# Four attention and feed-forward layers on one core: the order of two ScalarE instructions in a slot of the 16-head attention

### What is the reference?

```python
def _L0_xattn_ref(x, y, log_seqs, pad_id, Wq, Wk, Wv, Wo, bo):
    ...
    q = (x @ Wq).reshape(b, -1, H, HD).transpose(0, 2, 1, 3)      # H = 16, HD = 8
    k = (y @ Wk).reshape(b, -1, H, HD).transpose(0, 2, 1, 3)
    v = (y @ Wv).reshape(b, -1, H, HD).transpose(0, 2, 1, 3)
    mask = (log_seqs == pad_id)[:, None, None, :]
    scores = jnp.where(mask, NEG, jnp.einsum('bhqd,bhkd->bhqk', q, k))
    probs = jax.nn.softmax(scores / np.sqrt(HD), axis=-1)
    attn = jnp.einsum('bhqk,bhkd->bhqd', probs, v)
    attn = attn.transpose(0, 2, 1, 3).reshape(b, -1, H * HD)
    return attn @ Wo + bo

x = x + _L0_xattn_ref(_layernorm(x, axis=-1), ctx_1024, itok_BxS2_0_99, 0, ...)
```

### What was edited?

ScalarE's program of a slot had the evacuation of the transposed heads (`heads_T`, pA to aT) before the exponentials; now it has the exponentials before the evacuation. Nothing else differs.

```diff
--- before.py
+++ after.py
@@ -548,10 +548,10 @@
                     attended((t - OE) // TB)
                 if live(t + 10) and t + 10 >= QT:
                     normalise(t + 10)
+                if live(t - UN):
+                    exponentials((t - UN) // TB, (t - UN) % TB)
                 if live(t - HT):
                     heads_T(t - HT)
-                if live(t - UN):
-                    exponentials((t - UN) // TB, (t - UN) % TB)
                 if even(t) and live(t - 2):
                     shifts((t - 2) // TB)
                 if t % QT == 1 and live(t + 7):
```

### What did one profiled run look like?

The page is one execution under the profiler, slowest core; times in us unless marked ns, Lnnn a source line. Parts: engine busy times, 40 slices in busy tenths (PEclk is TensorE's granted clock), DMA queues, the critical chain, the costliest instruction groups (busy, mean ns, idle before and its releaser), DMA issues. The chain is left out here.

```text
span 1747.8 us, 22962 instructions
## 1 busy us (share of the span) xinstructions
PE 1236.1 (71%) x6809; PEld 897.0 (51%) x6809; DVE 1038.8 (59%) x3414; ACT 591.7 (34%) x1121; POOL 261.1 (15%) x237
## 2 busy tenths in 40 slices
PE   3388769999957652304770488599999999857862
PEld 1255559898944452102540355367777777525541
DVE  6478654666548855661134478456555656446868
ACT  1265214444432220001120365234444444335641
POOL 0233000010001000072254232000000000022302
PEclk9589869999975555556885599699999999867995
DMA  7242000000000040002420342000000000014301
GB/s 235 75 119 72 2 0 2 1 1 0 1 1 1 0 160 0 0 30 90 120 63 26 93 113 61 1 1 1 1 1 0 0 1 1 1 42 112 107 7 48
DMA packets 60100, 69.42 MB, mean 40 GB/s; under 512 B 11744, under 2 KB 41696, under 8 KB 59616
## 3 DMA queue, kind: packets, MB, share of 16 engines
q1 hardware_dynamic: 56672, 61.79, 12.3%
q0 software_dynamic: 3328, 6.43, 1.2%
HBM read 44.99 MB, written 23.59 MB: 39 GB/s over the span
## 5 line engine op out<-in xcount | busy, mean ns | idle before, releaser
L568 POOL TENSOR_TENSOR mha_ks<-KS,w_ctx 104x1024 fp32r<-104x1024 f32 (+1 forms) x48 | 90.8, 1892 | 759.9 <-POOLq L99 543.7
L2080 DVE SCALAR_TENSOR_TENSOR tree_hl<-tree_pH,tree_hh 128x512 fp32r<-128x512 f32 x192 | 132.3, 689 | 94.0 <-ACT tree_hh L1977 92.1
L1977 ACT ACTIVATE tree_hh<-tree_pH 128x512 fp32r<-128x512 f32 x192 | 114.6, 597 | 146.4 <-PE tree_pH L1881 146.4
L590 DVE TENSOR_REDUCE mha_nm<-mha_pS 128x16 f32<-128x1024 f32 x96 | 116.9, 1218 | 38.3 <-PE mha_pS L428 38.3
L428 PE MATMUL mha_pS<-mha_ks,mha_qs 96*128 96x256 f32 (+1 forms) x384 | 85.9, 354 | 46.0 <-DVE mha_nm L590 16.0
L1894 PE MATMUL tree_pY<-tree_hh,w2h 128*128 128x512 f32 x192 | 101.0, 526 | 4.3 <-DVE tree_hl L2080 4.2
L1222 ACT ACTIVATE ffn_hid<-ffn_pH,w_ffn 128x512 f32<-128x512 f32 x128 | 85.4, 687 | 54.5 <-PE ffn_pH L1147 53.8
L530 ACT ACTIVATE XH<-mha_pST 128x1024 f32<-128x1024 f32 x96 | 97.9, 1020 | 12.3 <-PE mha_pST L449 12.0
L428 PEld LDWEIGHTS mha_pS<-mha_ks,mha_qs 96*128 96x128 f32 (+1 forms) x384 | 62.9, 225 | 69.1 <-issue 27.1
L1331 DVE SCALAR_TENSOR_TENSOR ffn_acc<-ffn_pE,ffn_wt,ffn_acc 128x128 f32<-128x128 f32 x192 | 54.0, 344 | 70.9 <-PE ffn_pE L1160 70.9
L1160 PEld LDWEIGHTS ffn_pE<-W2R,ffn_hid 128*128 128x128 f32 x768 | 93.8, 193 | 4.4
(11 more groups left out here) (441 smaller groups left out, 2878.1 us busy)
## 6 DMA issues: line engine op xcount, KB each, us to landing
mha_qs<-queries SPq DMA_DIRECT2D x72, 256.0 KB, 4.1
queries<-mha_qh SPq DMA_DIRECT2D x24, 256.0 KB, 2.1
queries<-mha_ql SPq DMA_DIRECT2D x24, 256.0 KB, 2.5
w_tree_full<-in_tree_full_dram SPq DMA_DIRECT2D x1, 4224.0 KB, 13.8
exp_W<-in_L_W_dram SPq DMA_DIRECT2D x32, 128.0 KB, 2.5
slots_in<-route_zero SPq DMA_DIRECT2D x40, 64.0 KB, 1.9
w_rot<-in_rot_dram SPq DMA_DIRECT2D x1, 2307.0 KB, 8.8
X<-in_x_dram SPq DMA_DIRECT2D x8, 256.0 KB, 5.5
```

The lines of the kernel that those rows point to most:

```text
L568: pool.tensor_tensor(ks[b % KB][0:K1, :, :, :], kb, hb, ALU.mult).then_inc(s["k"], 1)
L590: dve.tensor_reduce(nm[:, t, :], pS[:], AX.X, ALU.max, negate=True).then_inc(s["nm"], 1)
L1977: act.activation(hh[k % 2][:], pH[k % 2][:], ACT.Relu).then_inc(s["h"], 1)
L2080: dve.scalar_tensor_tensor(hl[k % 2][:], pH[k % 2][:], 0.0, hh[k % 2][:], ALU.max, ALU.subtract).then_inc(s["lo"], 1)
```

### What were the times without the change?

| | |
|---|---|
| median of 3 runs | 1744.58 us (1744.57 to 1752.91) |
| profiled execution, its own time | 1749.75 us |
| profiled execution, span | 1747.8 us |
| granted TensorE clock, mean | 0.804 |
| TensorE matmuls / weight loads busy | 1236.1 us (71%) / 897.0 us (51%) |
| VectorE busy | 1038.8 us (59%) |
| ScalarE busy | 591.7 us (34%) |
| GpSimd busy | 261.1 us (15%) |
| ScalarE, exponentials (L530) | 96 of 1020 ns, 97.9 us |
| TensorE, transposed scores (L449) | 384 matmuls, 66.2 us |

### What did the forecast say?

No engine was taken as full: TensorE's fixed order and its waits bound the attention calls. Per call +1.8, +0.9, -0.7 and +1.8 make +3.8 us, +11 for three, 10 taken: 1755 us, range 1747 to 1762.

### Did it help?

Run time went up by 0.51%.

| | before | after |
|---|---|---|
| median, 12 runs each, on one chip | 1748.29 us (1744.56 to 1752.91) | 1756.00 us (1752.64 to 1763.15) |
| profiled execution: own time / span | 1749.75 / 1747.8 us | 1754.91 / 1753.0 us |
| granted TensorE clock, mean | 0.804 | 0.816 |
| exponentials: ScalarE idle before them, ended by the transposed scores | 12.0 us, 12 times | 84.8 us, 75 times |
| `tokens` (L466): TensorE idle before it, ended by the heads' evacuation | 2.8 us, 6 times | 37.0 us, 72 times |

The changed kernel is slower, by about half a percent: the ratio of the runs is 1.0051, 95% interval 1.0036 to 1.0066, which is 6 to 12 us. Two further executions of it, outside these 12, took 1754.91 us (the profiled one) and 1749.38 us.

A forecast was written before the change was run, and what follows sets the result against it.

The forecast's parts named there:

- That the swap costs time: Attention calls: `tokens` shares a PSUM bank with the transposed heads, waits for `aT`, begins at 130.66 instead of 130.07.
- 0.6 us for each slot with queries: Three slots a call: everything behind `tokens` follows it on TensorE, then through qh and ql; +1.8 us a call.
- 0.3 for each with x transposes: Three slots a call: `tokens` moves by 0.74 us, some 0.4 falls into the key stack wait; +0.9 us a call.
- 0.1 back in the even slots: Seven even slots a call: the output waits for the shifts' evacuation nT, which comes 0.1 us earlier; -0.7 us a call.
- Other odd slots hide the delay: Odd slots without queries or x transposes: the delay disappears in the wait for GpSimd; no term in the sum.
- The drain: Four slots of 2.14 us become output, scores^T, exponentials, evacuation, tokens in a row, about 2.6; +1.8 us a call.
- 3.8 us a call, 11 in all, 10 taken: Sum of the slot terms over the three attention calls, giving 1755 us; slower by over 0.5% had chance 0.62.
- The strongest way out: If the evacuation did not hold `tokens`, only earlier nT counts, 24 waits by 0.1 us: 1742 us; no separate chance given.

### Why was the prediction right?

**That the swap costs time, because `tokens` waits for the evacuated heads of its own slot.** It held, and it is the main cause. `tokens`, TensorE's transposes of the attention back to tokens (L466), writes the PSUM bank which ScalarE still has to read the transposed heads from (L540). The swap put the exponentials (about 0.9 us of ScalarE) ahead of that read, so TensorE, which goes through its steps in order, stops at `tokens`: 2.8 us in 6 waits became 37.0 us in 72, and the three attention calls grew by 12.3 us. The attention works in slots, one for each tile of 128 tokens; in a period of four slots one has TensorE's queries and the one ahead of it its x transposes, both behind `tokens`. With `tokens` put behind these two steps the same swap took 0.11 us off each period (13.05 to 12.94 us) instead of adding 0.78 (13.27 to 14.05). With `tokens` made to wait for the exponentials and the heads evacuated on time the kernel took 1791.6 us against 1750.9; that shows the direction alone, as this kernel had losses besides, among them a lower TensorE clock (0.95 instead of 1.00 in the first call). The Trainium skill, PSUM — Partial Sum Buffer, section Terms, says that a write of TensorE and a read of ScalarE must not meet in one bank; by that rule the wait could not simply be dropped. No run here tried it.

**0.6 us for each slot with queries, 0.3 for each with x transposes, 0.1 back in the even slots.** The sum held, two of its parts did not. By the starts of the scores, the slot with queries grew by 0.75 us (3.24 to 3.99), the one with x transposes by 0.14 (3.26 to 3.40), and the even ones without queries shrank by 0.11. That makes 0.78 us a period where 0.8 was forecast; that the two misses cancel is luck. The slot with queries is dearer since the exponentials did not start when the transposed scores were there (129.68), but at 129.90: the late x transposes of the slot ahead had pushed three more ScalarE steps (the evacuations of xT and OT, and a normalisation) behind them. In the last such slot, which has no normalisation, the growth is 0.58 us. The slot with x transposes is cheaper since more of the delay fell into TensorE's wait for GpSimd's key stack, 0.61 us instead of 0.4: the weight loads of the next scores followed those of the output by 0.83 us before and by 0.22 after.

**Other odd slots hide the delay.** They did from slot 25 on: 3.25 to 3.27 us from scores to scores with either order. The odd slots behind the queries took 3.63 us with either order for another reason: there the heads come late from VectorE, the exponentials have run by then, and `tokens` is not delayed. From slot 24 to 31 the call even gained 0.34 us, as the output no longer waits for the shifts' evacuation (12.5 us of waits to none).

**The drain, the slots without new scores: 2.6 us a slot instead of 2.14, 1.8 us a call.** The sum held, with two misses that cancel. Most of these slots take 2.48 us, against 2.13 to 2.20 before, so they grew by about 0.3 each and not by 0.46; but six slots grew (by 0.15 to 0.35 us), not four, and together they make 1.69 us a call. With only the drain in the old order its slots went back to 2.13 to 2.20 us, and slots 31 to 37 got 1.8 us a call shorter. Whether `tokens` or the output behind it is what holds the next slot there was not separated: both wait for the same evacuation.

**3.8 us a call, 11 in all, 10 taken; 1755 us.** The calls grew by 4.15, 4.06 and 4.08 us between first and last `tokens`: about 2.1 from the slots with queries, 0.4 from those with x transposes, 0.8 back in the even slots, 1.7 from the drain, and a term that was left out, the filling of the pipeline, +0.62 us between slots 10 and 12, the first with a late `tokens`. The measured difference is 7.7 us by the medians and 6 to 12 by the interval, so 12.3 lies just above its upper end. In the pair of profiles 2.0 us come back ahead of the first `tokens`, and 5.6 us outside the three calls, in code that the change does not touch. Of these, 3.0 between the second and the third call need no change of ScalarE's order, as a kernel with the old order had the shorter time there too. Another 2.9 behind the first call come from an earlier rise of TensorE's clock, and that the change brings it is neither shown nor ruled out. The time itself, 1755 forecast and 1756.0 measured, is nearer than the working deserves: it starts from 1744.6 us, the median of three runs, where twelve give 1748.3, and adds 10 us where 7.7 were measured, and the two differences cancel in part.

**The strongest way out: `tokens` not held by the evacuation, 1742 us.** The wait was there, so it did not come about. What that case would be like is seen with `tokens` behind the queries and the drain left out: 0.11 us less in a period and 2.1 us in slots 12 to 31 of the three calls, close to the 2.4 us foreseen for this case.

### What carries over to other kernels?

The order of two steps on an engine that is 34% busy still decides when its short result comes out: put first what another engine's program order is blocked on, not what is ready first or takes longest. In this kernel the short evacuation (0.28 us) ahead of the long exponentials (0.9 us) was worth 6 to 12 us. Ask of each evacuation who waits for the bank and not only who reads the data; here that was `tokens` on TensorE, and the independent x transposes and queries stood still behind it. If a step must wait for a bank, place independent work of the same slot ahead of it: that alone took 0.22 us off each period of four slots in the old order. And do not take the sum of the waits for the loss: 37.0 us of waits cost 12.3 us in the calls. The Trainium skill, Perfetto Trace Analysis, section Matmuls, advises to rotate independent groups of matmuls through different banks, so that the evacuation of one overlaps the matmuls of the next; the 72 waits that ended with the evacuation, 0.51 us each on average, agree with its reason, and a rotation was not run.

### What did the runs show of the hardware?

A delay ahead of a stretch at the low clock did not reach its end here. The feed-forward stage behind the first call began 3.2 us later in the changed kernel (its first transposes at 251.11 instead of 247.92), and by 273 us only 0.34 us were left. The windows show the TensorE clock in that stretch, first before, then after. Columns: window, its length, busy time and instructions of TensorE's matmuls, its weight loads, VectorE, ScalarE and GpSimd, granted clock, DMA share, GB/s.

```profile
256.00:261.00 5.00, 5.00 (x17) 3.71 (x18) 0.00 (x0) 3.22 (x4) 0.00 (x0) 0.50 0.00 0
261.00:266.00 5.00, 5.00 (x21) 4.20 (x20) 0.00 (x0) 1.97 (x3) 0.00 (x0) 0.57 0.02 3
266.00:271.00 5.00, 5.00 (x34) 4.51 (x34) 2.26 (x9) 1.82 (x3) 0.00 (x0) 1.00 0.01 2
```

```profile
256.00:261.00 5.00, 1.89 (x7) 1.45 (x8) 2.37 (x14) 1.02 (x3) 0.00 (x0) 0.50 0.00 0
261.00:266.00 5.00, 5.00 (x27) 3.94 (x27) 0.00 (x0) 4.29 (x6) 0.00 (x0) 0.88 0.00 0
266.00:271.00 5.00, 5.00 (x36) 4.56 (x36) 1.92 (x8) 1.48 (x3) 0.00 (x0) 1.00 0.02 5
```

Before, TensorE worked from 256.6 us at 0.50, which is the lower level of 1.2 GHz, and had the full 2.4 GHz only some 9 us later; in the changed kernel it began at 259.8 and had it within 3 us. Matmuls of 0.63 us at the low level took 0.40 at the high one. The other four profiles fall into the same two kinds. From the first transposes of this stage to the next ones 24.9 us passed before, and 24.7 with the old ScalarE order and `tokens` behind the queries (rise 8.2 us after the start); in the changed kernel 22.1, and 21.9 to 22.2 in the three other kernels in which `tokens` comes late (rise 2.2 to 3.1 us after the start). With one profile of each this fits a return of some 2.8 us that comes with the late `tokens`, but does not show it.

The clock can also fall inside the attention calls. In the changed kernel, with 37.0 us of waits for ScalarE at `tokens`, TensorE had 2.4 GHz from the first `tokens` of each call to the last but for 0.2 us. Where `tokens` was made to wait for the exponentials with ScalarE in the old order, with 56.5 us of such waits, it was at 1.2 GHz for over 10 us in each call, in two or three stretches; its matmuls were busy for 76% of the first call there, against 81% in the changed kernel (windows 104 to 208 and 104 to 194 us). That the longer waits brought the clock down is argued from these figures; no run tests it.
